# A fused attention and channel-mix kernel: receptance and value product both two blocks late, key products between the rotary steps, their weight loads on ScalarE's queue, the last residual on VectorE

**Profiler page.** How to read it: one execution, slowest core, us unless ns; L and a number is a source line. 1 busy time by engine, 2 the same in 40 slices (tenths; PEclk the granted TensorE clock), 3 DMA queues, 4 the chain that set the end, 5 groups by cost and what they waited for, 6 DMA issues and landing times.

```text
span 2770.1 us, 38163 instructions; the slowest of 8 cores (2713.3 to 2770.1 us)
## 1 busy us (share of the span) xinstructions
PE 2099.5 (76%) x13231; PEld 916.3 (33%) x13456; DVE 1729.0 (62%) x2953; ACT 1095.8 (40%) x1261; POOL 1065.5 (38%) x1060
## 2 busy tenths in 40 slices
PE   4417586888878787887978787887878788687966
PEld 1103242433323233333423243333423333243422
DVE  2314556759575666847666684956667494666745
ACT  3211443627233352625424262634524263352621
POOL 1323333344343434433344443433343343335324
PEclk9658898999989899898989899998989999899978
DMA  9986576776767677666667767566876756677443
GB/s 251 277 279 157 158 168 191 199 198 162 190 215 177 200 196 209 157 183 197 183 203 208 212 178 188 173 173 195 201 216 185 187 171 159 193 200 213 133 142 137
DMA packets 340776, 527.44 MB, mean 190 GB/s; under 512 B 220016, under 2 KB 220144, under 8 KB 337008
## 3 DMA queue, kind: packets, MB, share of 16 engines
q1 hardware_dynamic: 340592, 524.99, 67.8%
HBM read 392.78 MB, written 81.79 MB: 171 GB/s over the span
## 4 chain that ended last, share of the span: by engine, by line
DVE 32%; PE 24%; DMA 14%; issue 9%; POOL 9%; SPq 9%; ACT 2%; POOLq 0%; DVEq 0%; ACTq 0%
DVE P L780 8%; PE pj L605 7%; DVE rsc L754 5%; PE pj L586 5%; SPq L355 5%; DMA aT<-ao 5%; DMA sinb<-sind 4%; DVE small L696 4%; DVE small L697 4%; PE pj L544 3%; PE sB L468 2%; PE sA L468 2%; POOL small L1119 2%; DVE xr L841 2%; DVE xk L849 2%
## 5 line engine op out<-in xcount | busy, mean ns | idle before, releaser
L988 ACT ACTIVATE P<-sB,small 128x1024 bf16<-128x1024 f32 (+1 forms) x304 | 325.1, 1069 | 241.6 <-PE sB L505 241.0
L1118 POOL TENSOR_SCALAR small<-small 128x1 f32<-128x1 f32 x256 | 61.0, 238 | 934.0 <-DVE small L698 934.0
L482 PE MATMUL sA<-hfm,ring 128*128 128x512 bf16 x1004 | 263.8, 419 | 143.4 <-DVE rsc L754 141.9
L544 PE MATMUL pj<-ring,kact 128*128 128x512 bf16 x969 | 273.5, 410 | 104.3 <-DVE kact L802 95.2
L988 ACT ACTIVATE P<-sA,small 128x1024 bf16<-128x1024 f32 (+2 forms) x304 | 311.0, 1023 | 85.4 <-PE sA L505 83.2
L586 PE MATMUL pj<-xk,ring 128*128 128x512 bf16 x992 | 261.6, 412 | 75.0 <-DVE xk L849 62.5
L1129 POOL TENSOR_TENSOR qT<-rsc 128x512 bf16<-128x512 f32 x128 | 166.4, 1321 | 372.4 <-DVE rsc L754 372.4
L523 PE MATMUL av<-vx,P 128*128 128x65 bf16 x4480 | 184.5, 196 | 151.1 <-DVE P L780 149.1
L482 PE MATMUL sB<-hfm,ring 128*128 128x512 bf16 x1011 | 248.2, 402 | 59.7 <-DVE rsc L754 58.9
L605 PE MATMUL pj<-ring,aT 128*128 128x512 bf16 x993 | 249.1, 399 | 41.2 <-DMA aT<-ao 36.2
L780 DVE TENSOR_TENSOR P<-P,tri 128x1536 bf16<-128x1536 bf16 (+3 forms) x256 | 261.3, 1022 | 20.5 <-ACT P L988 20.3
(11 more groups left out here) (63 smaller groups left out, 3140.7 us busy)
## 6 DMA issues: line engine op xcount, KB each, us to landing
xs<-x SPq DMA_DIRECT2D x126, 512.0 KB, 6.3
ring<-wv_bf SPq DMA_DIRECT2D x124, 512.0 KB, 7.7
ring<-wk_bf SPq DMA_DIRECT2D x124, 512.0 KB, 7.7
ring<-wo_bf SPq DMA_DIRECT2D x64, 512.0 KB, 6.1
yst<-ys SPq DMA_DIRECT2D x64, 512.0 KB, 3.1
ring<-wr_bf SPq DMA_DIRECT2D x64, 512.0 KB, 10.6
ys<-yst SPq DMA_DIRECT2D x64, 512.0 KB, 4.5
out<-ys SPq DMA_DIRECT2D x64, 512.0 KB, 2.8
```

The lines of the kernel that those rows point to most:

```text
L482: m = e.matmul(sS[wi][:, BS * half:BS * (half + 1)], ring[:, w:w + 128], hfm[:, BS * ci:BS * (ci + 1)], start=ci == 0, stop=ci == 7)
L544: m = e.matmul(pj[g % 2][:, :], kact[:, BS * dk + 128 * tj:BS * dk + 128 * (tj + 1)], ring[:, w:w + BS], start=dk == 0, stop=dk == 7)
L988: e.activation(out=view(buf, BS * s + qlo, [[2560, 2], [1, BS - qlo]]), in_=view(sS[i % 2], qlo, [[BS, 2], [1, BS - qlo]]), func=AF.Exp, s ...
```

**Starting point.**

| what | value |
|---|---|
| time, median of 3 (lowest to highest) | 2771.09 us (2761.99 to 2774.22) |
| profiled execution: its time, and the span of its trace | 2771.64 us, 2770.1 us |
| TensorE busy | 2099.5 us, 76% of the span |
| VectorE busy | 1729.0 us, 62% |
| ScalarE busy | 1095.8 us, 40% |
| GpSimd busy | 1065.5 us, 38% |
| mean granted clock of TensorE, core 0 | 0.889 |
| DMA | 527.44 MB, 190 GB/s, share of 16 engines 67.8% |
| `ys<-yst` (512 KB reload of y), `out<-ys` (store): median to landing | 4.5 us, 2.8 us |
| `ring<-wr_bf` (512 KB weight chunk): median to landing | 10.6 us |

**Computes.**

```python
q, k, v = rope(ln(x) @ Wq.T + bq), rope(ln(x) @ Wk.T + bk), ln(x) @ Wv.T + bv   # rope over all 1024 columns
# 16 heads of 64; a row attends to itself and the 512 rows before it
a = softmax(mask(q @ k.T / 8)) @ v
y = x + ln(a @ Wo.T + bo)
h = ln(y)
hp = h shifted by one row, the first row of a sequence zero
xr = mu_r * h + (1 - mu_r) * hp
xk = mu_k * h + (1 - mu_k) * hp
f = sigmoid(xr @ W_r.T) * (square(relu(xk @ W_k.T)) @ W_v.T)
out = y + ln(f)
```

**Patch.**

- The receptance product moves from block `it - 1` to block `it - 2`: it fills rounds 0 to 3 of the attention, and the value product follows in rounds 4 to 7. The stage of four key groups goes; all eight key groups now stand two ahead of each q and k step.
- The rotary products of q and k have a buffer each; the one of q lies in the attention's `P[0]`, `xk` in `P[1]`, and the tables have three buffers in place of two, loaded from round 5 of the attention on.
- `xk` no longer comes from a difference on GpSimd: ScalarE scales the older rows (`older_k`) and VectorE adds (`mix_k`), behind the attention and between the output groups. `mix_r` runs in the q and k steps.
- The last residual is one VectorE operation (`final`) after ScalarE has taken the mean from y (`y_less_mean`); GpSimd's `add_out` goes. y is reloaded in rounds 2, 3, 6 and 7.
- GpSimd makes the negative means, and `h2T` has two buffers.
- The weight chunks due from the end of the attention to the end of the q and k steps are issued by ScalarE, in program order with its other work.

```diff
-    rsc = sb("rsc", [128, 4 * BS], F32)
+    rsc1 = sb("rsc", [128, 4 * BS], F32)
+    rsc = [P[0][:, 0:8 * BS].bitcast(F32), rsc1[:, :]]
...
+    xk = P[1][:, 0:8 * BS]
+    umk = [P[0][:, 2 * BS * i:2 * BS * (i + 1)].bitcast(F32) for i in range(4)]
+    umr = [P[i][:, 8 * BS:10 * BS].bitcast(F32) for i in range(2)]
...
+    def use(name, b, c, point, first):
...
+                first = max(first, given[i - NCH], load_at[i - 1])
...
+            use("wr", it - 2, c, at(it, "r1" if c < 2 else "r3"), at(it - 1, "p2" if c < 2 else "p3"))
...
+            use("wv2", it - 2, c, at(it, "tail"), at(it, "r%d" % c))
...
+            first = at(it, ("tail", "tail", "v7", "p0")[p])
+            use("wk2", it - 1, p, at(it, "p%d" % p), first)
+            use("wq", it + 1, p, at(it, "p%d" % p), first)
+            use("wk", it + 1, p, at(it, "p%d" % p), first)
...
+    def load_weights(e, point):
+
+        for i in range(NCH, len(uses)):
+            if load_at[i] != point:
+                continue
+            n, b, c = uses[i]
...
+            s, v = given_by(i - NCH)
+            e.dma_start(out=ring[:, CH * (i % NCH):CH * (i % NCH + 1)], in_=wbf[n][:, CH * c:CH * (c + 1)])._wait_ge(
+                s, v).then_inc(d_ring[i % NCH], 16)
...
+                if fin and r in (2, 3):
+                    load_y(it - 2, r - 2)
+                if fin and r >= 6:
+                    put_out(it - 2, r - 6)
+                    load_y(it - 2, r - 4)
...
+                if r >= 5:
+                    load_cs(it + 1, r - 5)
...
         def qk_phase(it, b):
             for p in range(4):
+                k_group(b, 2 * p)
+                k_group(b, 2 * p + 1)
                 if has(it):
                     for wi in range(2):
                         qk_group(it, p, wi, 0)
                         qk_group(it, p, wi, 1)
-                k_group(b, 4 + p)
...
+            def fill(f, part):
+                if not has(it - 2):
+                    return
                 if f < 8:
-                    if has(it - 2):
-                        f_half(it - 2, f, part)
-                elif has(it - 1):
-                    r_half(it - 1, f - 8, part)
+                    r_half(it - 2, f, part)
+                else:
+                    f_half(it - 2, f - 8, part)
...
+            fill(15, 0)
+            fill(15, 1)
...
+        def final(b, tj):
+
             stt, mv, rs, nm = lns["f", tj % 2]
-            e.tensor_scalar(oa[tj % 2][:, :], oa[tj % 2][:, :], mv[:, 0:1], rs[:, :], ALU.subtract, ALU.mult)._wait_ge(
-                g_rs["f"], n_t(b, tj)).then_inc(v_fn, 1)
+            e.wait_ge(g_rs["f"], n_t(b, tj))
+            e.scalar_tensor_tensor(ys[tj % 2][:, :], oa[tj % 2][:, :], rs[:, :], ys[tj % 2][:, :], ALU.mult, ALU.add)._wait_ge(
+                a_yb, n_t(b, tj)).then_inc(v_out, 1)
...
-                i = e.scalar_tensor_tensor(rsc[:, BS * o:BS * (o + 1)], src, bias, tabs[q2][:, :], ALU.add, ALU.mult)
-                if half == 0 and (it > 0 or p > 0 or wi > 0):
-                    i._wait_ge(g_rope, n_ropeg(it, p, wi, q2) - 2)
+                i = e.scalar_tensor_tensor(rsc[wi][:, BS * o:BS * (o + 1)], src, bias, tabs[q2][:, :], ALU.add, ALU.mult)
+                if half == 0 and (it > 0 or p > 0):
+                    i._wait_ge(g_rope, n_ropeg(it, p, wi, q2) - 4)
...
-            e.scalar_tensor_tensor(xk[:, BS * c:BS * (c + 1)], dx[c % 2][:, :], muks[:, c:c + 1],
-                                   h2T[:, PITCH * c + 15:PITCH * c + 527], ALU.mult, ALU.add)._wait_ge(
-                g_dx, n_8(b, c)).then_inc(v_mk, 1)
+            e.scalar_tensor_tensor(xk[:, BS * c:BS * (c + 1)], h2T[b % 2][:, PITCH * c + 16:PITCH * c + 528],
+                                   muks[:, c:c + 1], umk[c % 4], ALU.mult, ALU.add)._wait_ge(
+                a_uk, n_8(b, c)).then_inc(v_mk, 1)
...
+                if fin and r >= 4:
+                    gate(b2, 2 * r - 8)
+                    if r > 4:
+                        final(b2, r - 5)
...
+                if fin and 4 <= r < 7:
+                    gate(b2, 2 * r - 7)
...
+            for c in range(4):
+                mix_k(b1, c)
+            if fin:
+                final(b2, 3)
...
+                if tj < 2:
+                    mix_k(b1, 4 + 2 * tj)
+                    mix_k(b1, 5 + 2 * tj)
...
+                    rope(it + 1, p, 0, 0)
+                    rope(it + 1, p, 0, 1)
+                square(b1, 2 * p)
+                square(b1, 2 * p + 1)
                 if p == 3:
+                    mix_r(b1, 6)
+                    mix_r(b1, 7)
+                if nxt:
+                    rope(it + 1, p, 1, 0)
+                    rope(it + 1, p, 1, 1)
+                if p == 0 and att:
+                    stats_y(it, 3)
+                if p < 3:
+                    mix_r(b1, 2 * p)
+                    mix_r(b1, 2 * p + 1)
...
+        def y_less_mean(b, tj):
+            stt, mv, rs, nm = lns["f", tj % 2]
+            e.wait_ge(d_yl[tj % 2], n_two(b, tj))
+            e.activation(out=ys[tj % 2][:, :], in_=ys[tj % 2][:, :], func=AF.Identity, bias=nm[:, :])._wait_ge(
+                g_nm["f"], n_t(b, tj)).then_inc(a_yb, 1)
...
+        def older_k(b, c):
...
+            i = e.activation(out=umk[c % 4], in_=h2T[b % 2][:, PITCH * c + 15:PITCH * c + 527], func=AF.Identity,
+                             scale=omk[:, c:c + 1])
+            if c >= 4:
+                i._wait_ge(v_mk, n_8(b, c) - 4)
+            i.then_inc(a_uk, 1)
...
+                if fin and r > 4:
+                    y_less_mean(b2, r - 5)
...
+                if g < 4:
+                    older_k(b1, g)
+                if g == 1:
+                    load_weights(e, at(it, "tail"))
+                if g == 3 and fin:
+                    y_less_mean(b2, 3)
...
+            for p in range(4):
+                relu(b1, 2 * p)
+                relu(b1, 2 * p + 1)
+                older_r(b1, 2 * p)
+                older_r(b1, 2 * p + 1)
+                if p == 0 and att:
+                    norm_y(it, 3)
...
-        def add_out(b, tj):
-            sl = tj % 2
-            e.wait_ge(d_yl[sl], n_two(b, tj))
-            e.tensor_tensor(ys[sl][:, :], oa[sl][:, :], ys[sl][:, :], ALU.add)._wait_ge(
-                v_fn, n_t(b, tj)).then_inc(g_out, 1)
...
-            i = e.tensor_tensor(dx[c % 2][:, :], h2T[:, PITCH * c + 16:PITCH * c + 528],
-                                h2T[:, PITCH * c + 15:PITCH * c + 527], ALU.subtract)
```

More of the change, by code:

```diff
@@ L80, in build_core @@
     bvb = sb("bvb", [128, 8], BF16)
-    small = sb("small", [128, 8 + 2 + 8 + 8 * 16], F32)
-    omu, neg4, mhalf = small[:, 0:8], small[:, 8:9], small[:, 9:10]
-    rc = [small[:, 10 + 4 * i:14 + 4 * i] for i in range(2)]
+    small = sb("small", [128, 16 + 2 + 8 + 8 * 16], F32)
+    omr, omk, neg4, mhalf = small[:, 0:8], small[:, 8:16], small[:, 16:17], small[:, 17:18]
+    rc = [small[:, 18 + 4 * i:22 + 4 * i] for i in range(2)]
     lns = {}
@@ L124, in build_core @@
     d_wst, d_wlt = sem("d_wst"), two("d_wlt")
-    d_x, d_x0, d_cs, d_hf, d_hx, d_ax = two("d_x"), two("d_x0"), two("d_cs"), two("d_hf"), two("d_hx"), two("d_ax")
+    d_x, d_x0, d_hf, d_hx, d_ax = two("d_x"), two("d_x0"), two("d_hf"), two("d_hx"), two("d_ax")
+    d_cs = [sem("d_cs%d" % i) for i in range(3)]
     d_yl, d_yo, d_yt = two("d_yl"), two("d_yo"), two("d_yt")
@@ L170, in n_cs @@
     def n_cs(b, p):
-        return 32 * (2 * b + p // 2 + 1)
-    POINT = {n: i for i, n in enumerate(["r0", "r1", "r2", "r3", "r4", "r5", "r6", "r7", "tail", "v3", "vw",
+        return 32 * ((4 * b + p) // 3 + 1)
+    POINT = {n: i for i, n in enumerate(["r0", "r1", "r2", "r3", "r4", "r5", "r6", "r7", "tail", "v3", "v7",
                                          "p0", "p1", "p2", "p3"])}
@@ L225, in given_by @@
         return m_f, n_8(b, 7)
-    LATE = [(n, c) for n in ("wo", "wr", "wk2", "wv2") for c in range(4)]
-    STAGE = [P[0], P[1], kact, xr, xk, tr]
-    LSTAGE = [xr, xk, tr]
+    STAGE = [P[0], P[1], kact, xr, h2T[1], tr]
+    LSTAGE = [xr, h2T[1], tr]
     def stage(t):
@@ L235, in late_temp @@
         return kact[:, CH * (j % 2):CH * (j % 2 + 1)]
+    def load_weights(e, point):
[3 more added lines that the diff above has]
+            n, b, c = uses[i]
+            if i < 2 * NCH:
+                e.wait_ge(d_wst, 16 * NCH)
+            if b == 0 and (n, c) in LATE:
+                j = LATE.index((n, c))
+                e.wait_ge(d_wlt[j % 2], 16 * (j // 2 + 1))
+            s, v = given_by(i - NCH)
+            e.dma_start(out=ring[:, CH * (i % NCH):CH * (i % NCH + 1)], in_=wbf[n][:, CH * c:CH * (c + 1)])._wait_ge(
+                s, v).then_inc(d_ring[i % NCH], 16)
     def program_sync(e):
@@ L387, in program_sync @@
         for it in range(NIT + 2):
-            att, nxt = has(it), has(it + 1)
-            b2 = it - 2
+            att, nxt, fin = has(it), has(it + 1), has(it - 2)
             for r in range(8):
[L391 to L395, removed]
```

(244 more changed lines are left out.)

229 lines of the change are left out of this document (78 added, 151 removed).

**Effect.** Change in run time: +11.2%.

The changed kernel takes 3082.97 us (median; 3068.88 to 3124.64), against 2772.65 us before on the same chips: a ratio of 1.112 (95% interval 1.104 to 1.119). Its profiled execution took 3090.17 us, with a span of 3088.6 us on core 2, and the granted clock of that core is 0.834, where the slowest core of before had 0.889.

What follows compares the result with a forecast made beforehand. The prediction took TensorE to set the pace, stopping where VectorE had not delivered. Gains of 269 us of waits and 69 us of clock, less 30 us at the ends, gave about 308 us: 2465 us, 8 in 10 between 2370 and 2600.

Steps and rivals of the forecast that it cites:

- four old waits for VectorE: TensorE's stops before q and k groups, first value group and first key group: 358.5 us, three quarters (269 us) counted as gain.
- VectorE keeps up there: In the q and k steps: VectorE 36.88 us busy of 57.80, some 6 us added, against about 42 us of matmuls.
- The 308 us of the forecast's sum: Whole kernel: 269 us of waits and 69 us of clock, less 30 us at the ends, about 308 us saved.
- The attention is nearly full ... and stays about as long: Attention stage: TensorE 52.13 us and VectorE 50.50 us busy in 56.50 us, its length to stay about the same.
- The sentence on how it might get slower: Reload chain and late weight chunks together eat the gain, ending near 2850 us; chance of slower by over 0.5%: 0.08.
- the y reload chain: Inside the attention: store 2.8 us, load 4.5 us, twice a pass; if it shows, 220 us or more over 15 passes.
- late weight chunks: Weight chunks queued behind ScalarE's work come 10.6 us late once a pass, costing 170 us.
- 69 us of gain from the clock: TensorE's matmuls run slow after waits, estimated at 100 us more than the waits; 69 us of it counted as gain.

**Why the prediction was wrong.**

The main cause of the slowdown: the change put transfers and conversions with a deadline behind slower ones, in queues that run in order and on the DMA engines that the queues share, and TensorE waited for them at four places in nearly every pass, 506.2 us in all. Two of these together are as large as the whole loss of 310 us. The last residual moved into the final rounds of the attention, where the reload of a y tile waits in the sync queue for the store of another and ScalarE's exponentials wait behind the reload; with y tiles 2 and 3 reloaded into a buffer of their own the kernel took 2931.74 us, 151 us less. ScalarE issued its weight chunks ahead of the attention's last transposes; with all chunks from the sync queue, those behind the last transpose, it took 2925.42 us, 158 us less. With both it took 2767.12 us, the time before. With the other two places mended alone it took 2887.88 us, 195 us less; their cost hid what the new order of the products gains.

- The prediction counted four old waits for VectorE (rotary products, squares, mix), 358.5 us, and three quarters of them, 269 us, as gain. The mechanism was right: 18.5 us are left at these places, and one pass does its q and k steps and all key groups in 49.84 us, where the same work took 51.36 + 14.40 us. VectorE keeps up there, as forecast, 39.03 us busy beside 43.40 us of TensorE.
- That step stands in its direction: with all four places mended (y tiles 2 and 3 reloaded apart, the weights from the sync queue, the first relus before the norm, the value chunks all in round 0) and the order of the products as changed, the kernel took 2597.97 us, 0.934 of the time before, some 179 us less. The 308 us of the forecast's sum are not reached even so; new waits stand in it, 53.9 us for the receptance mix among them.
- The step that failed is "The attention is nearly full ... and stays about as long". It set busy times against the length of the stage, and not the distance between a transfer's issue and its use. Its 56.50 us also left out the first 8.88 us of the stage, with 6.22 us of the wait for the squares: cut at the first score, the attention of one pass took 65.38 us. After the change it took 87.05 us, with ScalarE at 49.85 us busy (49.44 before) and VectorE at 46.40 us (59.20 before): it is longer by waiting. TensorE's busy time went from 54.80 to 61.38 us; about 3.5 us of that are matmuls that ran behind the stage before, and the granted clock of the stage fell from 0.92 to 0.86.
- The v and output products weren't in the sum at all. They went from 27.63 to 46.78 us, with 15.51 us of one wait for a transpose while the DMA engines were full.
- The sentence on how it might get slower named two of the right causes, the y reload chain at 220 us or more and late weight chunks at 170 us, and gave slower a chance of 0.08. The chain measured 151 us. The chunks came late for another reason than the prediction gave, which was ScalarE's queue: the value chunks that TensorE waited for (85.0 us of waits) were issued by the sync engine, one a round, behind that round's transpose. Issuing all four in round 0, together with the order of the relus, saved 195 us, and the order of the relus alone 73 us, so by difference about 122 us belong to the chunks. ScalarE's chunks did harm by coming too early: they held up the transpose.
- Not foreseen: the first key groups have to be read out by relu, which ScalarE's program put behind a norm of y that waits for GpSimd. That order cost 95.6 us of waits and 73 us of time.
- The prediction added 69 us of gain from the clock, and the clock went the other way: the slowest core was granted 0.834 instead of 0.889. After the 15.51 us wait nine matmuls took 3.48 us, where sixteen took 3.61 us in the kernel before. With all four mended the slowest core had 0.909, and the same 13456 matmuls kept TensorE busy 2101.9 us instead of 2194.2 us.

A queue of their own did not keep the weight chunks out of the transpose's way; what the other queue is worth with the same order of issue, no run separates. The Trainium skill says in "DMA: Bandwidth & Descriptors", section "Issuing engines are not separate DMA queues", that transfers of all issuing engines run on the same 16 DMA engines and interleave. The trace agrees: while TensorE stood for the transpose the engines were at a share of 1.06 and 270 GB/s, with chunks of ScalarE's queue in flight.

**What to carry to other kernels.**

When work is moved to another place in a loop, go through every in-order queue entry by entry: what must each one wait for, what stands behind it, and how long from issue to use with the landing times of that stage. A sum of busy times, or of the waits that go, does not show the waits that come. A store followed in the same queue by a reload of its buffer stopped everything behind it for about 10 us here; give the reload a buffer that is already free (151 us here). Issue bulk prefetches behind the small transfer that the next stage needs (158 us here, with the queue changed in the same edit).

**What was not expected of the hardware.**

The same VectorE instruction took quite different times in the two kernels. These are groups of the view of lines, kept apart by form (shapes, count | busy us, mean ns | idle before); first the kernel before, then after:

```profile
L780 DVE TENSOR_TENSOR P<-P,tri 128x1536 bf16<-128x1536 bf16 x96 | 164.1, 1709 | 10.9 <-ACT P L988 10.7
L802 DVE TENSOR_TENSOR kact<-dx 128x512 bf16<-128x512 bf16 x128 | 80.7, 630 | 163.0 <-ACT dx L1008 162.9
```

```profile
L762 DVE TENSOR_TENSOR P<-P,tri 128x1536 bf16<-128x1536 bf16 x96 | 91.4, 952 | 48.7 <-ACT P L954 48.6
L784 DVE TENSOR_TENSOR kact<-rel 128x512 bf16<-128x512 bf16 x128 | 128.4, 1037 | 118.2 <-ACT rel L974 117.7
```

The mask went from 1709 to 952 ns and the square from 630 to 1037 ns. The change took GpSimd's additions of y (`add_out`) and differences for `xk` out of the attention, where the masks run, and moved squares beside its `rope_sum` in the q and k steps. The same split shows inside the kernel before, where two squares with the same shapes took

```profile
1395.28 0.42 DVE L802 TENSOR_TENSOR kact<-dx 128x512 bf16<-128x512 bf16 x1 [1.79 <-ACT dx L1008]
1402.27 1.05 DVE L802 TENSOR_TENSOR kact<-dx 128x512 bf16<-128x512 bf16 x1
```

the first with GpSimd idle, the second inside this pair of additions:

```profile
1401.77 2.67 POOL L1129 TENSOR_TENSOR kT<-rsc 128x512 bf16<-128x512 f32 x2 [1.52 <-DVE rsc L754]
```

Of its 128 squares the 86 with no long GpSimd operation beside them took 420 to 427 ns and the 42 beside `rope_sum` 1040 to 1059 ns. Its masks of this shape took 947 to 960 ns alone, as all 96 do after the change, mostly about 1244 ns beside the differences and about 2777 ns beside `add_out` alone. So a VectorE operation of these kinds was slowed whenever a long GpSimd operation ran beside it; the traces show this, and no run changed that alone.
